# Two selective-scan stages: twelve passes in a loop body, contiguous decay writes, dx copied by another engine, six more pairs with B in the triangles

**Trace summary.** One profiled execution on the slowest core, in us unless ns is written; L12 is line 12 of the kernel. 1 busy time (PEld: TensorE's weight loads), 2 busy tenths in 40 slices (PEclk: granted clock), 3 DMA queues, 4 the chain that ended last, 5 costly groups with the idle time before them and its releaser, 6 DMA issues. The chain is left out here.

```text
span 16772.7 us, 317764 instructions
## 1 busy us (share of the span) xinstructions
PE 15179.4 (91%) x72472; PEld 9783.2 (58%) x72568; DVE 15863.9 (95%) x42443; ACT 14933.6 (89%) x26177; POOL 14169.2 (84%) x11720
## 2 busy tenths in 40 slices
PE   8888999999999999999799999999999999997788
PEld 3335666666666666666566666666666666663233
DVE  6999999999999999999899999999999999996899
ACT  7778999999999999999799999999999999993688
POOL 4667888988988988989798988989989989895677
PEclk9999999999999999999899999999999999998899
DMA  2004555445545555545454455444545555452000
GB/s 43 16 17 71 88 87 85 85 84 86 87 86 86 86 87 86 86 84 85 69 87 86 87 87 88 86 85 85 88 85 87 87 87 88 85 86 51 20 16 14
DMA packets 1146581, 1251.57 MB, mean 75 GB/s; under 512 B 919520, under 2 KB 938620, under 8 KB 1144700
## 3 DMA queue, kind: packets, MB, share of 16 engines
q0 software_dynamic: 202752, 1006.72, 31.4%
q1 hardware_dynamic: 938596, 221.43, 11.0%
q10 hardware_dynamic: 3352, 2.14, 0.1%
HBM read 152.05 MB, written 71.35 MB: 13 GB/s over the span
## 5 line engine op out<-in xcount | busy, mean ns | idle before, releaser
L1241 DVE SCALAR_TENSOR_TENSOR w_rbuf<-w_pz,w_bct,w_rbuf 128x192 f32<-128x192 f32 x10752 | 3851.2, 415 | 108.9 <-PE w_pz L1717 67.7
L1241 DVE SCALAR_TENSOR_TENSOR h_rbuf<-h_pz,h_bct,h_rbuf 128x192 f32<-128x192 f32 x10752 | 3851.7, 415 | 107.5 <-PE h_pz L1717 67.7
L1504 POOL TENSOR_TENSOR w_sm<-w_sm,w_rbuf 128x768 f32<-128x768 f32 x1536 | 3176.5, 2068 | 11.7 <-DVE w_rbuf L1241 1.0
L1504 POOL TENSOR_TENSOR h_sm<-h_sm,h_rbuf 128x768 f32<-128x768 f32 x1536 | 3168.7, 2063 | 11.3 <-DVE h_rbuf L1241 0.6
L1535 POOL TENSOR_TENSOR h_cbuf<-h_cbuf,h_dxs 128x384 f32<-128x384 f32 x2176 | 2390.6, 1113 | 694.9 <-ACT h_cbuf L1367 577.1
L1721 PE MATMUL h_pz<-h_cbuf,h_tri 128*128 128x384 f32 x6144 | 2690.0, 520 | 297.6 <-DVE h_rbuf L1241 222.6
L1721 PE MATMUL w_pz<-w_cbuf,w_tri 128*128 128x384 f32 x6144 | 2690.0, 520 | 295.2 <-DVE w_rbuf L1241 221.2
L1535 POOL TENSOR_TENSOR w_cbuf<-w_cbuf,w_dxs 128x384 f32<-128x384 f32 x2176 | 2389.9, 1115 | 650.1 <-ACT w_cbuf L1367 556.5
L1367 ACT ACTIVATE w_cbuf<-w_pe_e 128x1024 f32<-128x1024 f32 x2304 | 2388.7, 1037 | 364.1 <-PE w_pe_e L1701 353.3
L1367 ACT ACTIVATE h_cbuf<-h_pe_e 128x1024 f32<-128x1024 f32 x2304 | 2391.6, 1038 | 336.1 <-PE h_pe_e L1701 326.2
L1717 PE MATMUL w_pz<-w_cbuf,w_tb 128*128 128x192 f32 x12288 | 2576.1, 333 | 114.6 <-DVE w_rbuf L1241 89.9
(11 more groups left out here) (377 smaller groups left out, 24903.4 us busy)
## 6 DMA issues: line engine op xcount, KB each, us to landing
h_held<-h_rbuf POOLq DMA_DIRECT2D x576, 768.0 KB, 6.0
w_held<-w_rbuf POOLq DMA_DIRECT2D x576, 768.0 KB, 6.0
h_lt<-pieces_s SPq DMA_DIRECT2D x512, 96.0 KB, 5.9
h_held<-h_held POOLq DMA_DIRECT2D x128, 384.0 KB, 3.9
w_lt<-pieces_s SPq DMA_DIRECT2D x512, 96.0 KB, 6.7
w_held<-w_held POOLq DMA_DIRECT2D x128, 384.0 KB, 3.9
pieces_s<-h_pieces SPq DMA_DIRECT2D x384, 48.0 KB, 2.1
pieces_s<-w_pieces SPq DMA_DIRECT2D x384, 48.0 KB, 2.1
```

The lines of the kernel that those rows point to most:

```text
L1241: ins = v.scalar_tensor_tensor(place(g, u, (P % 2) * 2 + m), pz[:, P % 2, m * DX:(m + 1) * DX], bct[:, par, g * 2 * NX + NX + n + m:g * 2 ...
L1504: tt(sm[:, g], sm[:, g], rbuf[:, (g * UN + u) // 4 % 3, u % 4 * 4:u % 4 * 4 + 4], ALU.add).then_inc(s_add, 1)
```

**Starting point.**

| | before |
| --- | --- |
| median of three runs | 16777.28 us |
| the profiled execution, its time | 16774.51 us |
| its span | 16772.7 us |
| busy: VectorE / TensorE / ScalarE / GpSimd | 95% / 91% / 89% / 84% of the span |
| granted TensorE clock, mean | 0.984 |
| from one loop turn to the next (six passes), width axis | 648 us |

**Task.**

```python
def selective_scan(u, delta, A, B, C, D):
    A = jnp.clip(A, -5.0, 5.0)
    dA = jnp.einsum('bld,dn->bldn', delta, A)
    dB_u = jnp.einsum('bld,bld,bln->bldn', delta, u, B)
    c = jnp.concatenate([dA[:, 1:], jnp.zeros_like(dA[:, :1])], axis=1)
    c = jnp.flip(c, axis=1)
    c = jnp.cumsum(c, axis=1)
    c = jnp.exp(jnp.minimum(c, 15.0))
    c = jnp.flip(c, axis=1)
    x = jnp.cumsum(dB_u * c, axis=1) / (c + 1e-06)
    y = jnp.einsum('bldn,bln->bld', x, C)
    return y + u * D
```

**Change tried.** The loop body of an axis stage becomes twelve passes, so that it is entered 5 times instead of 10. The table `decay` is written by VectorE alone, in four operations that write runs of 16 bf16 values without gaps, where before sixteen operations of three engines wrote with a stride of 16 values. The copy of dx from PSUM for GpSimd (128x384) goes from VectorE to ScalarE. Twenty instead of fourteen pairs are wide, and so 54 instead of 48 have scaled triangles; GpSimd keeps 34 pairs, with pair 3 in place of pair 95. The slots of the projections, of the fills and of a few other steps are dealt anew. The test for free ring space is written differently and waits for the same counts.

```diff
         NT2 = NT // (2 * TB)
-        BODY = 6
+        BODY = 12
         TURNS = (NT2 - 2) // BODY
...
         X_BIAS, DT_BIAS = 4, 19
-        X_SLOTS = {4: (0,), 5: (1,), 6: (2,), 7: (3,), 8: (4,), 9: (5,), 10: (6, 7), 11: (8, 9), 12: (10,), 13: (11,)}
-        DT_SLOTS = {20: (0, 1), 21: (2,), 22: (3,), 23: (4,), 24: (5,), 25: (6,), 26: (7,), 27: (8,)}
-        BC_SLOTS = {35: (0,), 36: (1,), 37: (2,), 38: (3,), 39: (4, 5)}
+        X_SLOTS = {4: (0,), 6: (1, 2), 7: (3,), 8: (4,), 9: (5,), 10: (6, 7, 8), 11: (9,), 13: (10,), 14: (11,)}
+        DT_SLOTS = {20: (0, 1), 21: (2,), 22: (3,), 23: (4,), 24: (5,), 25: (6,), 26: (7, 8)}
+        BC_SLOTS = {37: (0, 1), 38: (2, 3), 40: (4, 5)}
         Y_SLOTS = {52: (0,), 53: (1, 2, 3, 4), 55: (5,)}
-        O_SLOTS, Z_SLOTS = (60, 61, 62), (75, 76, 77)
-        XS_CH = 0
-        SX_AT, DT_AT, LOG_AT, BC_AT = (1, 2), (3, 2), (4, 0), (5, 2)
+        O_SLOTS, Z_SLOTS = (59, 60, 61), (73, 76, 77)
+        XS_CH, COPY_AT = 0, (11, 0)
+        SX_AT, DT_AT, LOG_AT, BC_AT = (2, 0), (3, 2), (4, 0), (5, 2)
         P1_AT, P2_AT, O_AT, SZ_AT = (5, 2), (6, 2), (8, 2), (9, 2)
-        STEPS_U, SUFFIX_U, REST_U, PIECE_U, RESID_U = 17, 19, 25, 28, 36
-        XC_P, PREFIX_P, GATED_P, GATE_P, TURN_P, COPY_P = 19, 38, 57, 82, 86, 88
-        LESS, PLAIN, MORE = [35], [33], [3, 2, 82]
-        OTHER = [P for P in range(4, PAIRS) if P % 8 in (3, 5, 7) and P not in LESS]
-        WIDE = [P for P in range(PAIRS) if P % 8 == 1 and P not in PLAIN] + MORE
+        STEPS_U, SUFFIX_U, REST_U, PIECE_U, RESID_U = 16, 19, 26, 29, 38
+        XC_P, PREFIX_P, GATED_P, GATE_P, TURN_P = 19, 40, 59, 83, 85
+        EXTRA, LESS, PLAIN, MORE = [], [35, 95], [33], [2, 4, 18, 20, 40, 60, 76, 82, 94]
+        OTHER = [P for P in range(PAIRS) if P % 8 in (3, 5, 7) and P not in LESS or P in EXTRA]
+        WIDE = [P for P in range(PAIRS) if P % 8 == 1 and P not in PLAIN + EXTRA] + MORE
         SCALED = sorted(OTHER + WIDE)
         NS2, RING = len(SCALED), 6
-        FILLS = {0: ((1, 1, 1),), 2: ((1, 2, 0), (1, 2, 1)), 4: ((2, 0, 0),), 5: ((2, 0, 1),), 7: ((2, 1, 0),)}
+        FILLS = {0: ((1, 1, 0), (1, 1, 1)), 2: ((1, 2, 0), (1, 2, 1)), 4: ((2, 0, 0), (2, 0, 1))}
         EARLY = sorted((c, j, b) for c in range(2) for x in FILLS.values() for ahead, j, b in x if c < ahead)
...
-                def make_decay(d):
-                    return v.tensor_scalar(decay[:, :, :, d], asel.rearrange("p (m n) -> p m n", n=NX),
-                                           low4[:, d:d + 1], None, ALU.mult)
+                def make_decay(lo, hi):
+                    n = (hi - lo) * NX
+                    return v.tensor_tensor(decay[:, lo:hi].rearrange("p m n d -> p (m n) d"),
+                                           asel[:, lo * NX:hi * NX].unsqueeze(2).broadcast_to([128, n, 16]),
+                                           low4[:].unsqueeze(1).broadcast_to([128, n, 16]), ALU.mult)
...
-                def dx_copy(F, o):
-
-                    dve.wait_ge(s_dxt, F + 1)
-                    if not (isinstance(F, int) and F < 2):
-                        dve.wait_ge(s_xo, F * len(OTHER) - len(OTHER))
-                    v.tensor_copy(dxs[:, o].rearrange("p g d -> p (g d)"), px[:, o, 0:2 * DX]).then_inc(s_dxs, 1)
-
                 def place(g, u, at):
...
                 make_xc(0, 0, 0)
-                for d in range(3):
-                    make_decay(d)
+                make_decay(0, 3)
                 prefix(0)
-                for d in range(3, 9):
-                    make_decay(d)
+                make_decay(3, 6)
+                make_decay(6, 9)
                 make_gate(0, 0, 0)
-                for d in range(9, 11):
-                    last = make_decay(d)
-                last.then_inc(s_dec, 1)
+                make_decay(9, JQ).then_inc(s_dec, 1)
                 product(0, 0, 0, 3)
                 product(0, 0, 1, 3)
-                dx_copy(0, 0)
                 for T, par, third, half, first, last in bodies(dve):
...
+                def dx_copy(F, o):
+                    act.wait_ge(s_dxt, F + 1)
+                    if not (isinstance(F, int) and F < 2):
+                        act.wait_ge(s_xo, F * len(OTHER) - len(OTHER))
+                    a.activation(dxs[:, o].rearrange("p g d -> p (g d)"), px[:, o, 0:2 * DX], ACT.Copy).then_inc(s_dxs, 1)
+
                 def piece1(F):
...
                 sig_z(3, 0)
-                for d in range(13, 16):
-                    last = a.activation(decay[:, :, :, d], asel.rearrange("p (m n) -> p m n", n=NX), ACT.Identity,
-                                        scale=low4[:, d:d + 1])
-                last.then_inc(s_dec, 1)
+                dx_copy(0, 0)
                 for j in range(2):
...
                 piece3(0)
-                for d in range(11, 13):
-                    last = nc.gpsimd.tensor_scalar(decay[:, :, :, d], asel.rearrange("p (m n) -> p m n", n=NX),
-                                                   low4[:, d:d + 1], None, ALU.mult)
-                last.then_inc(s_dec, 1)
                 for P in OTHER:
...
                 pe.wait_ge(s_lt[0], 128)
-                pe.wait_ge(s_dec, 3)
+                pe.wait_ge(s_dec, 1)
                 for ch, j, b in EARLY:
```

More of the change, by code:

```diff
@@ L941, in kept_until @@
         def kept_until(ch):
-            return summed("add", *[x for x in RINGED if x[0] * UN + x[1] < 4 * ch + 4][-1])
+            mine = [x for x in RINGED if (x[0] * UN + x[1]) // 4 == ch]
+            return summed("add", *mine[-1]) if mine else None
         def sent_until(ch):
@@ L1269, in _ @@
                             product(F, q, P + 2 - PAIRS, base + f_at['BC'] + 1)
-                        if P == COPY_P and not last:
-                            dx_copy(F, q)
                         if P == GATED_P and not first:
@@ L1389, in r_group @@
                         if ch < 3:
-                            act.wait_ge(s_add, T * NA + kept_until(ch + 9))
+                            if kept_until(ch + 9):
+                                act.wait_ge(s_add, T * NA + kept_until(ch + 9))
                             if sent_until(ch + 9):
@@ L1393, in r_group @@
                         else:
-                            act.wait_ge(s_add, T * NA + NA + kept_until(ch - 3))
+                            if kept_until(ch - 3):
+                                act.wait_ge(s_add, T * NA + NA + kept_until(ch - 3))
                             if sent_until(ch - 3):
@@ L1454, in _ @@
                                     piece2(F)
+                                if at == COPY_AT:
+                                    dx_copy(F, q)
                                 if at == SZ_AT:
```

**Effect.** The edit saved 1.3% of the run time.

The kernel after takes 16559.1 us, median of 4 runs (16555.57 to 16572.36), beside 16780.21 us before in the same runs: the ratio is 0.9868, 95% interval 0.9853 to 0.9883, so it is 221 us (1.3%) faster. The profiled execution took 16572.36 us, with a span of 16570.6 us, 202.1 us less than the profiled execution before.

The account below looks back on a forecast made before the run. The prediction took VectorE as the bound, busy 2896 of 3000 us, ScalarE close behind. Turns -60, decay -25 and steady passes -105 sum to -190 us: 16777 to about 16590 us, 8 times in 10 between 16480 and 16730.

Parts of the forecast that it names:

- VectorE's saving in a steady pass: Steady axis passes: wide products and the moved dx copy save VectorE 1.6 us a pass; half counted, about -105 us.
- ScalarE's room: Steady axis passes: ScalarE's added 4.1 us a pass fits into its 5.6 us of waiting for exponents, nearly filling it.
- The collision: Steady axis passes: with ScalarE's idle time nearly full, its order and VectorE's collide; only 0.8 us a pass counted.
- the lost half: Steady axis passes: of VectorE's 1.6 us a pass, only 0.8 us was counted as gain, in 128 passes.
- The way to the other side: Axis stages: ScalarE bounds, its exponent wait unchanged; pass grows 1.3 us, +165 us, about 16860 us; slower given 0.10.
- Loop turns: Loops of the two axes: ten turns fewer at about 6 us each, about -60 us.
- Decay: Start of each axis: contiguous writing on VectorE ends some 12 us earlier, about -25 us for both axes.
- extra weight loads: TensorE in the axis stages: its columns stay the same and the added loads count as hidden, costing nothing.

**Why the prediction was right, and which of its terms were mis-sized.**

It forecast a gain of 190 us, to 16590 us (16480 to 16730); the kernel took 16559.1 us, 221 us less than before.

**The main cause.** VectorE was the bound, busy 2896 of 3000 us, and the change took work from it: six pairs a pass became one 384-wide product instead of two 192-wide ones, and the dx copy left. With this share of work alone put back as it was, and everything else kept, the kernel took 16770 us, 211 us of the 221 lost. With the copy alone put back 56 us were lost, so 155 us lie with the pairs; that GpSimd has pair 3 in place of pair 95 is among them and was not run by itself. With the slots alone put back it took 16573 us, 14 us more, which the measurement doesn't tell from nothing. What a part is worth depends on what stands beside it. Bodies of twelve alone brought 47 us (to 16734 us); from there, with the old slots, the new share and the contiguous decay together brought 161 us, and the new slots the last 14. But with the old share the new slots lose: there, with the contiguous decay beside them, the kernel with bodies of twelve went from 16734 to 16770 us, and a pass of the width axis from 106.94 to 107.85 us.

**VectorE's saving in a steady pass.** Forecast: 1.6 us of VectorE's work, half of it kept, since ScalarE would be nearly full and its order would collide with VectorE's: 105 us. Measured in the two profiled executions: a regular pass is 1.46 us shorter in the height axis (106.82 to 105.36) and 0.77 us in the width axis (106.96 to 106.19), 138 us in all. The work taken away was sized well. In a row without waits the next operation starts 0.65 us after the first of two 192-wide products and 0.46 us after a 384-wide product or copy, and 6 x 0.19 + 0.46 = 1.6 us; the copy put back alone cost 0.45 us a pass.

What the forecast lacked is VectorE's prefix scan, once a pass, which took 1.95 us instead of 1.51, as the GpSimd operation beside which it now stands ends later (last section). That leaves 1.16 us, and VectorE's busy time agrees: 193 us less in all, 44 us of it in the decay writes, and the rest over 128 passes is 1.16 us. The mean regular pass became 1.1 us shorter, so nearly all of this net saving was kept, where the forecast had half of 1.6 us: more than all of it in the height axis, where VectorE's idle time in a regular pass fell from 2.7 to 2.4 us, and two thirds in the width axis, where it rose from 2.8 to 3.2 us. That 0.8 came near 1.1 is partly luck: a loss that didn't come stood in for one that wasn't foreseen. No run had the scan alone at another place.

**ScalarE's room.** The forecast held that 4.1 us more would fit into 5.6 us of waiting for exponents. The work did fit: this wait fell from 257.3 to 54.0 us in 5000 us. The work was some 3.3 us (391 us more busy time, and 30 us of decay writes gone, over 128 passes). ScalarE, busy 2948 of 3000 us, now has more to do than VectorE, yet giving the copy back to VectorE made the kernel slower. The collision, the forecast's reason for the lost half, hardly showed: 0.8 us a pass would be 37 us more waiting in 5000 us, and VectorE's wait for ScalarE's c went from 50.5 to 45.5 us in the width axis and from 47.8 to 58.1 us in the height axis.

What did grow in the width axis is VectorE's wait for the sums of scaled pairs, 49.2 to 93.9 us in 5000 us, and that is the slots' doing. With the new share it was 40.1 us with the old slots; with the old share and bodies of twelve it was 49.0 us with the old slots and 94.7 us with the new ones. The height axis shows the same in a smaller size: 24.1 us with the old slots and 48.1 us with the new ones, at the new share. There the new share's gain and the new slots' loss cancel out, 49.3 us before the change and 48.1 after it. In the width axis the old slots gave about half of this back in waits for ScalarE's c (69.8 against 45.5 us), and a regular pass was 106.00 us. Why the width axis is hit harder stays open.

The way to the other side, ScalarE as the bound with its wait for exponents unchanged, was priced at 1.3 us a pass. Its own terms give more: 2820/3000 x 108 = 101.5 us busy, 5.6 us of waiting and 4.1 us of new work are 111.2 us, 3.2 us above the 108. It did not come about, as the wait shrank.

**Loop turns.** Forecast: ten turns of 6 us. The count was right, nine turns to four in each axis; the size was a little high. Bodies of twelve alone brought 47 us (interval 28 to 62), 4.7 us a turn; six had been read from a dipping 27 us window of the width axis, where the excess per turn is 5.8 us, while it is 4.6 us in the height axis.

**Decay.** Forecast: contiguous writes end some 12 us earlier in each axis, and all of that is gained, 25 us. This step failed: the first pass of an axis, in which their saving shows, is 8.2 us (height) and 5.4 us (width) shorter, 13.6 us in all, and the lighter pass has its part in that. The writes themselves did get faster, by more than forecast, and the wait moved to something else. Timeline of the kernel after at the start of the width axis (start us, us):

```profile
8171.59 11.19 DVE L1164 TENSOR_TENSOR w_decay<-w_rbuf,w_low 128x4608 bf16<-128x4608 f32 x2
8172.42 5.54 POOL L1477 TENSOR_TENSOR w_ab<-w_sf 128x384 f32<-128x384 f32 x1
...
8178.65 4.89 POOL L1482 TENSOR_TENSOR w_sf<-w_ab,w_pieces 128x384 f32<-128x384 f32 x1 [0.69 <-ACT w_pieces L1340]
...
8186.41 4.95 DVE L1164 TENSOR_TENSOR w_decay<-w_rbuf,w_low 128x4608 bf16<-128x4608 f32 x1
...
8190.53 3.88 SPq L1065 DMA_DIRECT2D w_lt<-pieces_s  x8
8201.03 1.41 PEld L1694 LDWEIGHTS w_pe_e<-w_decay,w_lt 128*128 128x128 bf16 x8 [13.07 <-DMA w_lt<-pieces_s]
```

VectorE is done with `decay` at 8191.4 us, 20.6 us after its prefix scan (8170.72), where before it was done 36.3 us after it (8283.01 to 8319.3): 15.7 us earlier. But TensorE's first exponents start only 6.1 us earlier after the scan (30.3 against 36.4 us; 8.1 us earlier in the height axis), because they now wait for `lt`. The chain that feeds `lt` goes over small GpSimd operations, and two of them, subtractions, took 5.54 and 4.89 us beside the large writes, where the same instructions take 0.83 and 0.92 us in the median pass. Before the change they were stretched too, to 3.21 and 2.42 us, and GpSimd was done with the chain 11.1 us after the scan; now it is done 14.4 us after it, so the faster writes made `lt` some 3 us later. The contiguous decay was not run alone, so its own share of the time is known only from these traces.

**TensorE.** Its extra weight loads are hidden, as the forecast had it: 1937 to 2028 us of loads in 3000 us, while from the old share to the new one, with the old slots and bodies of twelve in both, VectorE's wait for the sums of scaled pairs fell (49.0 to 40.1 us in 5000 us of the width axis, 49.7 to 24.1 in the height axis).

**What to carry to other kernels.**

When one engine is busy 97% of a stage and the next 94%, work can be moved until the idle time of the second is used up, but look what the move does to the other instructions of the first one: here 1.6 us were taken from VectorE, and its prefix scan, which came to stand beside another GpSimd operation, took 0.44 us of it back. How much of the rest is kept differs by stage: a pass became 1.46 us shorter in one axis and 0.77 in the other. Slots that are tuned for one share of work belong to it: judged with another share, they can look like a loss. A set-up step that is made faster pays only down to the next input that the consumer waits for; look what else feeds it, and which engine the faster step disturbs.

**What the runs showed of the hardware.**

VectorE and GpSimd waited for each other by whole operations. At the start of an axis two GpSimd subtractions of 128x384 took 5.54 and 4.89 us beside VectorE's contiguous writes of the table `decay`, 11.19/2 = 5.6 us each, against medians of 0.83 and 0.92 us, and each of them ended 0.7 to 0.8 us behind the end of such a write. It went the other way too: in every pass but the first of an axis, before the change and after it, VectorE's prefix scan ended 0.81 to 0.83 us behind the end of the GpSimd operation that was running when the scan started. That operation had 0.7 us to go before the change and 1.1 us after it, and the scan took 1.51 and 1.95 us; at the start of an axis, with none running, it took 0.96 us. The Trainium skill, "SBUF — State Buffer", section "Who interferes with whom", says that a VectorE instruction with two inputs in SBUF contends with a GpSimd instruction that reads SBUF; the trace agrees, as the contiguous writes and the scan are of that kind. But two such inputs are not the only case here: beside the strided writes before the change, which read one tile and one column of scalars, the same subtractions took 3.21 and 2.42 us.

A loop turn didn't cost a fixed time. Read from scan to scan, with bodies of twelve it was 4.5 us in the height and 7.0 us in the width axis with the old share and slots, 4.6 and 7.4 us with the old share and the new slots, 8.0 and 3.8 us with the new share and the old slots, and 7.4 and 3.7 us with the new share and slots: the share of work changes it, the slots hardly do. (Read at the ends of the passes, the last figure is 5.6 us; the pattern is the same.) TensorE's granted clock was 1.00 (2.4 GHz) in the steady stretch and 0.87 to 0.94, so in part the lower of its two levels, in the 27 us around a turn, in which TensorE was busy 20.6 to 24.0 us where the steady mean is 25.2. The Trainium skill, "Runtime: NRT & Kernel Launch", section "Instruction fetch mechanics", says that a taken branch to a target outside the instructions at hand forces a fetch before execution can go on. No run here separates that fetch from the refilling of the pipeline between the engines or from the lower clock, and why the turn depends on the share of work stays open.
